# A quantised feed-forward's second half: the order of quantisation and residuals, and another way to form factor rows

## What was changed

VectorE quantises chunks 0, 1 and 2, then does residual 0, quantises chunk 3, and does the other residuals. ScalarE's product for chunk 2 comes ahead of the first copy and the one for chunk 3 behind the first factor row. The diagonals for `deq2`, and the semaphore for them, are gone from GpSimd: TensorE loads a `deq2` column, repeated 128 times, as weights and multiplies it with the identity. The factor products of chunks 0 and 1 come ahead of the first transposes and wait for `deq2` alone.

```diff
             def scales(c):
-
-                pe.wait_ge(*need("f1_diag2", c + 1))
+                pe.wait_ge(*need("f1_deqd", 1))
                 if c > 1:
                     pe.wait_ge(*need("f1_rows", c - 1))
                 for t in range(NT):
-                    ins = nc.tensor.matmul(bank(2 + c % 2)[:, t * P:(t + 1) * P], C("ones"), spread_out[:, NT * c + t, :], start=True, stop=True)
+                    k = NT * c + t
+                    ins = nc.tensor.matmul(bank(2 + c % 2)[:, t * P:(t + 1) * P], f1s["deq2"][:, k:k + 1].broadcast_to([P, P]), ident,
+                                           start=True, stop=True)
                 ins.then_inc(sem("f1_yT"), 1)
...
+            scales(0)
+            scales(1)
             hidden_back(0)
             for c in range(NC):
-                scales(c)
+                if c > 1:
+                    scales(c)
                 if c + 1 < NC:
                     hidden_back(c + 1)
                 down(c)
...
-            pool.wait_ge(*need("f1_deqd", 1))
-            pool.wait_ge(sem("f1_up"), TILES)
-            for c in range(NC):
-                spread(c, f1s["deq2"]).then_inc(sem("f1_diag2"), 1)
...
             scaled(0)
             scaled(1)
+            scaled(2)
...
-                if c + 2 < NC:
-                    scaled(c + 2)
+                if c == 0:
+                    scaled(3)
...
-            for c in range(NC + 1):
-                if c < NC:
-                    quantise(c)
-                if c > 0:
-                    residual(c - 1)
+            quantise(0)
+            quantise(1)
+            quantise(2)
+            residual(0)
+            quantise(3)
+            for c in range(1, NC):
+                residual(c)
```

More of the change, by code:

```diff
@@ L175, in build @@
             "f1_ms2d": ("f1_h", 0), "lf_h": ("f1_h", 7), "f1_scaled": ("dt_moves", 1), "f1_deqd": ("dt_ctxsq", 1),
-            "f1_x": ("dt_fanned", 1), "f1_diag": ("dt_filled", 1), "f1_back": ("dt_ctx", 1), "f1_diag2": ("dt_next", 1), "f1_rows": ("gates", 5), "lo_ku": ("f1_total", 2), "lo_wo": ("f1_weights", 2), "lo_vw0": ("f1_abs", 2),
+            "f1_x": ("dt_fanned", 1), "f1_diag": ("dt_filled", 1), "f1_back": ("dt_ctx", 1), "f1_rows": ("gates", 5), "lo_ku": ("f1_total", 2), "lo_wo": ("f1_weights", 2), "lo_vw0": ("f1_abs", 2),
             "dt_iota": ("x_a0", NC), "dt_guess": ("y_a0", B), "dt_guess2": ("small_zeroed", 1),
```

## The program it belongs to

```python
def rmsnorm(x):
    return x * jax.lax.rsqrt(jnp.mean(x * x, axis=-1, keepdims=True) + EPS)

def act_quant(x):
    scale = 127.0 / jnp.clip(jnp.max(jnp.abs(x), axis=-1, keepdims=True), 1e-05)
    return jnp.clip(jnp.round(x * scale), -128.0, 127.0) / scale

def bitlinear(x, w, b):
    return jnp.einsum('bsd,fd->bsf', act_quant(rmsnorm(x)), weight_quant(w)) + b

h = gelu(bitlinear(x, w1, b1))              # 128 -> 512
x = x + jnp.tanh(g_ffn[1]) * bitlinear(h, w2, b2)   # 512 -> 128
```

## Where the time went without the edit

| what | value |
|---|---|
| time, median of 3 runs | 851.59 us (851.52 to 852.18) |
| the profiled execution's own time | 851.93 us |
| its span, slowest core | 850.1 us |
| TensorE, VectorE, ScalarE, GpSimd busy | 76%, 69%, 57%, 35% of the span |
| the chain that ended last: TensorE, VectorE, ScalarE | 57%, 23%, 12% of the span |
| `deq2` ready, end of L1423 | 375.47 us |
| ScalarE's product of a chunk's last tile, L1333 | 0.82 us in chunk 2 and in chunk 3 |
| table load behind the stage, L2514 | 400.07 us, 1.28 us |

### Its profile

The page is one execution under the profiler, slowest core; times in us unless marked ns, Lnnn a source line. Parts: engine busy times, 40 slices in busy tenths (PEclk is TensorE's granted clock), DMA queues, the critical chain, the costliest instruction groups (busy, mean ns, idle before and its releaser), DMA issues.

```text
span 850.1 us, 13375 instructions; the slowest of 8 cores (847.5 to 850.1 us)
## 1 busy us (share of the span) xinstructions
PE 645.2 (76%) x4843; PEld 399.1 (47%) x4846; DVE 588.2 (69%) x1247; ACT 482.1 (57%) x827; POOL 297.3 (35%) x255
## 2 busy tenths in 40 slices
PE   5698898969950017557798744689999999999995
PEld 2455343534320014225455311357777777767774
DVE  2677364864258885786467277378888888888883
ACT  3367637601360015466689264157777778777774
POOL 0456000481220000420556022155665554444550
PEclk9689999989985559688889876599999999999997
DMA  7286000000101000000000110220321414141010
GB/s 199 69 277 217 1 0 0 1 0 1 50 13 29 16 3 1 0 1 0 1 1 2 64 61 0 85 79 17 128 67 59 136 30 152 32 164 32 24 31 22
DMA packets 13280, 43.93 MB, mean 52 GB/s; under 512 B 3888, under 2 KB 5280, under 8 KB 10912
## 3 DMA queue, kind: packets, MB, share of 16 engines
q1 hardware_dynamic: 11088, 31.56, 11.9%
q10 hardware_dynamic: 2128, 11.52, 4.0%
HBM read 33.06 MB, written 0.13 MB: 39 GB/s over the span
## 4 chain that ended last, share of the span: by engine, by line
PE 57%; DVE 23%; ACT 12%; issue 5%; POOL 1%; DMA 1%; ACTq 0%; DVEq 0%; SPq 0%
PE ps L1756 5%; PE ps L357 4%; PE ps L1820 3%; PE ps L1855 3%; PE ps L364 3%; PE ps L1792 2%; PE ps L1880 2%; PE ps L1903 2%; PE ps L1848 2%; PE ps L1800 2%; PE ps L1860 2%; PE ps L249 2%; DVE big L1043 2%; PE ps L252 2%; PE ps L1228 2%
## 5 line engine op out<-in xcount | busy, mean ns | idle before, releaser
L469 POOL TENSOR_TENSOR scratch<-scratch,small 128x1024 f32<-128x1024 f32 x32 | 60.9, 1904 | 47.3 <-DVE small L524 47.3
L2182 POOL TENSOR_TENSOR scratch<-big 128x512 f32<-128x512 f32 x24 | 35.9, 1496 | 102.2 <-issue 92.9
L269 DVE TENSOR_TENSOR xn<-ps,scratch 128x512 f32<-128x512 f32 (+1 forms) x33 | 22.5, 683 | 47.0 <-ACT scratch L264 46.9
L1277 POOL TENSOR_TENSOR scratch<-constants,small 128x512 f32<-128x512 f32 x8 | 9.6, 1227 | 126.3 <-DVE small L1395 104.4
L1756 PE MATMUL ps<-big 128*128 128x128 f32 x384 | 51.5, 284 | 2.2 <-ACT big L1998 2.2
L1756 PEld LDWEIGHTS ps<-big 128*128 128x128 f32 x384 | 48.2, 197 | 9.9 <-issue 8.6
L259 ACT ACTIVATE scratch<-ps 128x512 f32<-128x512 f32 (+1 forms) x34 | 19.6, 577 | 58.4 <-PE ps L249 58.3
L524 DVE TENSOR_REDUCE small<-scratch 128x16 f32<-128x1024 f32 x32 | 39.0, 1218 | 16.3 <-ACT scratch L447 13.9
L357 PE MATMUL ps<-constants,scratch 128*128 128x128 f32 x256 | 40.1, 307 | 11.1 <-ACT scratch L418 9.2
L413 ACT ACTIVATE big<-ps 128x1024 f32<-128x1024 f32 x32 | 32.8, 1024 | 23.3 <-PE ps L357 23.2
L2202 POOL TENSOR_TENSOR big<-scratch 128x512 f32<-128x512 f32 x24 | 37.0, 1542 | 24.7 <-DVE scratch L2286 24.7
(11 more groups left out here) (394 smaller groups left out, 1930.4 us busy)
## 6 DMA issues: line engine op xcount, KB each, us to landing
big<-local_attn ACTq DMA_DIRECT2D x4, 2050.0 KB, 10.5
big<-fside SPq DMA_DIRECT2D x8, 1024.0 KB, 6.6
xn<-y SPq DMA_DIRECT2D x24, 192.0 KB, 2.6
big<-local_attn SPq DMA_DIRECT2D x2, 2050.0 KB, 10.8
big<-y SPq DMA_DIRECT2D x24, 128.0 KB, 2.3
big<-local_ffn ACTq DMA_DIRECT2D x4, 537.5 KB, 4.4
weights<-weights_d SPq DMA_DIRECT2D x1, 2100.5 KB, 13.1
constants<-constants_d SPq DMA_DIRECT2D x1, 1356.5 KB, 11.2
```

Of the source, the lines that this page charges most:

```text
L469: nc.gpsimd.tensor_tensor(by_head(prob[j % 3]), by_head(prob[j % 3]), per_head(mx[j % 2]), ALU.subtract)\
L2182: nc.gpsimd.tensor_tensor(by_pair(uq), by_pair(q_sw), shared_table(1, blk), ALU.mult).then_inc(sem("lo_uq"), 1)
```

## Timing with the edit

Run time went down by 1.1%.

The kernel takes 842.03 us instead of 851.56: the ratio is 0.9885, with a 95% interval of 0.9865 to 0.9904. The forecast was 843.1, in a range of 841.2 to 846.0.

What follows compares the result with a forecast made beforehand. No engine was full: the chunk chain waited behind residuals, with ScalarE the bound after the change, about 10.4 us. Some 8.5 us were to go: 851.59 - 8.5 = 843.1 us, range 841.2 to 846.0.

Steps and rivals of the forecast that it cites:

- The bound before: Second quantisation to next layer norm: no engine full; chunks 2 and 3 wait behind residuals, TensorE and ScalarE idle near 3 us each.
- The path after: Same stage: chunk 0 ready at about 378.0, transposes from 379.6, then ScalarE bound, last factor row near 391.4 instead of 400.05.
- The table load and the layer norm behind it follow at the same distances: Behind the last factor row: table load and layer norm keep their distances, so some 8.5 us go from the total.
- Nearly all of them from the reordered quantisation.: Source of the gain: nearly all of some 8.5 us come from VectorE's reordered quantisation.
- A colder TensorE through the stage would cost 1 to 2 us.: Risk in the same stage: a colder TensorE would take 1 to 2 us of the 8.5 us gain.
- The way to the other side: Factor products: slow repeated-column weight loads hold up every chunk, about 10 us, time about 853 us; chance of slower 0.03.

## Looking back

### Why the prediction was right, and where it was short

The kernel went from 851.56 to 842.03 us. Most of this was gained in one stage, from the instruction that makes `deq2`, the factors of the second quantisation, to the table load ahead of the next layer norm: it went from 24.8 to 16.0 us. The main cause is the new order in which VectorE quantises three chunks ahead of the first residual: put into the kernel before by itself, it shortened the stage from 24.8 to 18.4 us.

**The bound before.** The prediction said that chunks 2 and 3 waited behind residuals, with TensorE and ScalarE idle near 3 us for each. This held. With the order alone changed, TensorE's waits of 3.13 and 2.32 us for these chunks became none and 0.48 us, though the first transposes began no earlier.

**The path after.** It was to be: chunk 0 ready 2.5 us after the factors, sixteen factor products at the low clock to about 379.6, transposes, then ScalarE as the bound, its last factor row ending near 391.4 instead of 400.05. Measured: transposes from 379.56, copies from 381.30, the last factor row ending at 391.47, with `deq2` 0.25 us later in that core's trace. The quantisation of chunk 3 ended at 387.88, where about 387.5 was forecast, and did not hold ScalarE up. The stage lost 8.8 us where 8.5 were forecast.

**"The table load and the layer norm behind it follow at the same distances", so some 8.5 us go.** The first half held: the load starts 0.02 us behind the last factor row in both kernels, and the layer norm 0.01 us behind the load. What failed is that nothing further on was to change. The stretch from that table load to the one ahead of the third attention stage took 118.3 us instead of 119.6. In it the granted clock came back to 1.00 about 28 us after the table load instead of 32 (on seven of eight cores), and one round of the attention loop takes 4.03 us at the low clock and 3.15 at the high one. In the two profiled executions the slowest cores gained 8.8 us in the stage and 1.2 in this stretch and lost 0.4 elsewhere, 9.6 us in all. That the time still fell within 1.1 us of the forecast is no credit to this step, as the gain wasn't foreseen. It isn't the stage's length that decides: with the spreads written as well the stage took 19.4 us and the stretch 118.3, and with the order alone 18.4 and 119.3. What sets the end of that low spell stays open.

**"Nearly all of them from the reordered quantisation."** How far this holds depends on what is changed first. Put into the kernel before, the order brings 6.4 of the 8.8 us; put in behind the new factor products, which by themselves brought nothing (24.8 us), it brings all 8.8. The prediction named no such dependence. The 2.4 us beyond the order alone come from the missing spreads, the diagonals that GpSimd wrote for the old factor products: with the new order and the new products but with GpSimd still writing its spreads, the stage took 19.4 us, 1.0 more than with the order alone, and without the spreads 16.0.

With the old order kept, the new products without spreads gave chunk 2 a lead of 2.5 us, and it was lost again. TensorE waited 4.02 us for that chunk and then worked below the full clock, 0.66 and 0.75 on average over the next two stretches of 5 us. With TensorE's waits filled with useless products, the same kernel held 1.00 there, and the stage took 21.9 us. So the clock is shown to have taken those 2.5 us back. The filled kernel gains 0.4 more, since the kernel before ran part of chunk 1's product below the full clock too: there the residual of chunk 1 came 2.39 us after the transposes of chunk 2 began, in the filled kernel 1.97. The Trainium skill, "TensorE: Matmul & The Clock Gate", section "HAM oscillation — how this bites in real kernels", describes such a loop, in which a wait between two short bursts lets the gate fall so that each next burst starts cold. The trace agrees in kind: the clock fell 0.4 us into the transposes of chunk 2 and again as those of chunk 3 began, and they took 1.52 and 1.89 us against 1.07.

**"A colder TensorE through the stage would cost 1 to 2 us."** In the kernel after this did not occur: the clock was low until 6.1 us after `deq2` and then stayed up to the end of the stage. Two other cases bear on the size. In the kernel before, one core of the eight had its low spells some 1.6 and 5 us later than the rest, with VectorE's first passes as on the rest, and its stage took 26.5 us instead of 24.8. With GpSimd's unread spreads added to the change, the clock stayed at 0.50 until 12.6 us after `deq2` and the stage grew by 3.4 us, 1.1 of them because VectorE was slowed at the start; how much of the other 2.3 the clock took, and how much the later chunk 1, is not shown.

**The way to the other side**, a slow load of a repeated column, did not occur: sixteen such products took 3.78 us, and eight ordinary ones 2.02 at the same clock.

### What to carry to other kernels

When a residual stands in the queue of the engine that also feeds the next chunk, move the feeding ahead of it as far as the buffers allow, and count what is gained at the engine that is then the bound. A lead that one engine gains turns into a wait of TensorE if its next work isn't there yet; look at the granted clock behind that wait before the lead is counted, and judge two halves of a change together, as they needn't add up. Work on GpSimd that nobody waits for can still be paid for by VectorE beside it: here the second pass over a chunk took 1.95 us instead of 1.23.

### What the runs showed that was not expected

Useless products on TensorE made a stage faster, from 24.8 to 21.9 us, as the granted clock held at 1.00 in place of 0.66 and 0.75.

Four spreads on GpSimd that nothing read made the stage 3.4 us longer, though they ran for 5.54 us beside VectorE and had ended long before the stage did.

The new order and the new factor products without the spreads gave 6.4 us and 0 in the stage by themselves, and 8.8 together. With the spreads left in, the new products beside the new order cost 1.0 us.
